# DLRM tower on one core: transforms issued one and a half quads at a time, everything else of PE on column tiles

## What was changed

From quad 5 on, the cycles come in threes of quads. A three is two runs: first the two halves of one quad and the first half of the next, then that one's second half and both halves of the third. After each run of six matmuls come sums, MLP steps and look-ups. The MLP steps of the first two layers are issued as four matmuls on the four column tiles (32 columns of weights each) and no longer as one on the full array, except those at the end of the kernel. `plan_sides` spreads the steps and look-ups over the new cycles (a layer-0 tile's steps by 3 and 2, before by 2 or 3 in every pair of quads), and the planned times of the gathers and the order of ACT's drains follow.

```diff
-CYCLES = [(0,)] + [(at, at + 1) for at in range(1, TOTAL - 1, 2)] + [(TOTAL - 1,)]
+RUNS_FROM = 5
+
+def first_of_three(at):
+    return (at - RUNS_FROM) % 3 == 0
+
+CYCLES = [(0,)] + [(at, at + 1) for at in range(1, RUNS_FROM, 2)]
+for three in range(RUNS_FROM, TOTAL, 3):
+    CYCLES += [(three,), tuple(range(three + 1, min(three + 3, TOTAL)))]
...
+            while steps:
+                at = next(free)
+                runs_left -= 1
+                if layer > 0:
+                    count = 2 if t < CHUNKS - 1 and (first_of_three(at) or layer == 2) else 1
+                elif t < CHUNKS - 1:
+                    count = 3 if first_of_three(at) else 2
+                else:
+                    count = 2 if first_of_three(at) or len(steps) - 1 > 2 * runs_left else 1
+                sides[at] += steps[:count]
+                steps = steps[count:]
+            if layer == 0 and m < len(hots):
+                units = [("hot", hots[m], u) for u in range(UNITS)]
+                while units:
+                    at = next(free)
+                    count = 3 if first_of_three(at) else 2
...
-MADE_AHEAD = (8, 5, 7, 4, 6, 3, 5, 1)
+MADE_AHEAD = (8, 5, 6, 4, 5, 4, 5, 1)
...
+RUN_WORK, SUM_WORK = 1.68, 0.86
...
+            end = max(now + RUN_WORK + SUM_WORK * (1 if first_of_three(at) else 2) + side_work, now + 3 * PRODUCT_WORK)
...
-            def transform(at):
+            def transform(at, halves=(0, 1)):
...
-                for half in range(2):
+                for half in halves:
                     wait(pe, multiplied, 2 * at + half - PAIR_BANKS + 1)
                     for bank, (r, g, _) in enumerate(QUAD[n][2 * half:2 * half + 2]):
                         part = slice(EMB * r, EMB * (r + 1))
                         last = pe.matmul(tps[:, (2 * at + half) % PAIR_BANKS, bank, :], weights[part, n, :],
                                          eT[part, slot_of(t, g), :], start=True, stop=True)
...
-                    last = pe.matmul(banks[out_tile], [w1s, w2s][layer][:, k, m * PART:(m + 1) * PART],
-                                     [zs[:, t % 2, k, :], h1s[:, k % M1, :]][layer], start=k == 0, stop=end)
+                    whole = banks is last_banks
+                    for c in range(1 if whole else Q):
+                        cols = slice(0, PART) if whole else slice(EMB * c, EMB * (c + 1))
+                        last = pe.matmul(banks[out_tile][cols, :], [w1s, w2s][layer][:, k, m * PART:(m + 1) * PART][:, cols],
+                                         [zs[:, t % 2, k, :], h1s[:, k % M1, :]][layer], start=k == 0, stop=end)
...
-                together = len(steps) > 0
-                transform(at)
-                if not together and at > 0:
+                if at < RUNS_FROM:
...
+                if first_of_three(at):
+                    transform(at)
+                    if at + 1 < TOTAL:
+                        transform(at + 1, (0,))
+                else:
+                    transform(at, (1,))
+                    if len(cycle) == 2:
+                        transform(at + 1)
                     reduce(at - 1)
                 for _, t, layer, m, k in steps:
                     mlp(t, between_banks, layer, m, k)
-                look_ups(at)
-                if len(cycle) == 2:
-                    transform(at + 1)
-                if together:
+                for quad in cycle:
+                    look_ups(quad)
+                if first_of_three(at):
                     reduce(at - 1)
-                if len(cycle) == 2:
+                elif len(cycle) == 2:
                     reduce(at)
-                    look_ups(at + 1)
```

More of the change, by code:

```diff
@@ L160, in plan_sides @@
     for t in range(1, CHUNKS):
-        steps = batches(t, [("mlp", t - 1) + step for step in MLP_STEPS])
-        hots = [h for h, (t_, _) in enumerate(HOTS) if t_ == t + 1]
[L163 to L180, removed]
+        cycles = [cycle[0] for cycle in CYCLES if t * QUADS <= cycle[0] < (t + 1) * QUADS]
@@ new lines, in plan_sides @@
+        spare = cycles[-6:-1]
+        if t < CHUNKS - 1 and first_of_three(cycles[0]):
+            cycles = cycles[1:]
+        free = iter(cycles)
+        hots = [h for h, (t_, _) in enumerate(HOTS) if t_ == t + 1]
+        for layer, m in [(layer, m) for layer, (_, outs) in enumerate(LAYERS) for m in range(outs)]:
+            steps = [("mlp", t - 1) + step for step in MLP_STEPS if step[:2] == (layer, m)]
+            runs_left = 4
+            while steps:
[14 more added lines that the diff above has]
+                    count = 3 if first_of_three(at) else 2
+                    sides[at] += units[:count]
+                    units = units[count:]
@@ L181, in plan_sides @@
+    for k, at in enumerate(spare):
+        sides[at].append(("mlp", CHUNKS - 1, 0, 0, k))
     return sides
 UNITS_FROM = 7
-EARLY_AT = (41, 41, 43, 45, 47)
 SIDES = plan_sides()
@@ L208 @@
 LOOK_UPS = plan_look_ups()
-EARLY = [("mlp", CHUNKS - 1, 0, 0, k) for k in range(len(EARLY_AT))]
+EARLY = [("mlp", CHUNKS - 1, 0, 0, k) for k in range(5)]
 def by_scalar(h, u):
@@ L247, in use_of @@
     return ("hot", item[1]) if item[0] == "hot" else ("mlp", item[1], mlp_out(item[2], item[3]))
+STEPS_FROM = min(at for at in SIDES if steps_of(at))
 USES = list(dict.fromkeys([("hot", 0), ("hot", 1)] + [use_of(item) for at in SIDES for item in SIDES[at]]))
@@ L278, in plan_work @@
     for cycle in CYCLES:
[L279 to L283, removed]
+        at = cycle[0]
+        items = [item[0] for quad in cycle for item in SIDES[quad]]
+        side_work = STEP_WORK * items.count("mlp") + UNIT_WORK * items.count("hot")
+        if at < RUNS_FROM:
+            end = max(now + TWO_WORK * len(cycle) / 2 + side_work, now + 2 * len(cycle) * PRODUCT_WORK)
+            begins += [now, end - 3 * PRODUCT_WORK][:len(cycle)]
+            halves += [now + 1.5 * PRODUCT_WORK, now + 2.5 * PRODUCT_WORK, end - PRODUCT_WORK, end][:2 * len(cycle)]
+        else:
+            end = max(now + RUN_WORK + SUM_WORK * (1 if first_of_three(at) else 2) + side_work, now + 3 * PRODUCT_WORK)
+            begins += [now] * (2 if first_of_three(at) else 1)
+            halves += [now + (half + 1.6) * PRODUCT_WORK for half in range(3)]
         now = end
@@ L609, in _ @@
                 at = cycle[0]
-                if at == QUADS + 1:
+                if at == STEPS_FROM:
                     act.wait_ge(mlp_loaded, 16 * 5)
@@ L617, in _ @@
                         make_unit(*unit)
+                looked_up = [h for quad in cycle for h, u, part in LOOK_UPS[quad] if (u, part) == (UNITS - 1, PARTS_OF - 1)]
+                if at < RUNS_FROM or not first_of_three(at):
+                    drain_sums(at - 1)
                 drain_tiles(steps_of(at))
-                drain_sums(at - 1)
+                for h in looked_up:
+                    drain_hot(h)
+                if at >= RUNS_FROM and first_of_three(at):
+                    drain_sums(at - 1)
                 if len(cycle) == 2:
                     drain_sums(at)
-                for kind, *step in [item for quad in cycle for item in SIDES[quad]]:
-                    if kind == "hot" and step[1] == UNITS - 1:
-                        drain_hot(step[0])
                 for unit in units:
@@ L718, in _ @@
         def _(pe):
-            def transform(at):
+            def transform(at, halves=(0, 1)):
                 t, n = divmod(at, QUADS)
-                if t == 0 and n in [a for a, _ in LOADS]:
-                    pe.wait_ge(w_loaded[[a for a, _ in LOADS].index(n)], 16)
-                groups_there(pe, t, n)
-                for half in range(2):
+                if 0 in halves:
+                    if t == 0 and n in [a for a, _ in LOADS]:
+                        pe.wait_ge(w_loaded[[a for a, _ in LOADS].index(n)], 16)
+                    groups_there(pe, t, n)
+                for half in halves:
                     wait(pe, multiplied, 2 * at + half - PAIR_BANKS + 1)
@@ L819, in _ @@
                 steps = steps_of(at)
-                if at == QUADS + 1:
+                if at == STEPS_FROM:
                     pe.wait_ge(mlp_loaded, 16 * 5)
-                together = len(steps) > 0
-                transform(at)
-                if not together and at > 0:
+                if at < RUNS_FROM:
+                    transform(at)
+                    if at > 0:
+                        reduce(at - 1)
+                    look_ups(at)
+                    if len(cycle) == 2:
+                        transform(at + 1)
+                        reduce(at)
+                        look_ups(at + 1)
+                    continue
+                if first_of_three(at):
+                    transform(at)
+                    if at + 1 < TOTAL:
+                        transform(at + 1, (0,))
+                else:
+                    transform(at, (1,))
+                    if len(cycle) == 2:
+                        transform(at + 1)
                     reduce(at - 1)
```

## The computation

```python
e = jnp.stack([tbl_0[ids[:, 0]], ..., tbl_39[ids[:, 39]]], axis=1)   # 2048 x 40 x 32
vi, vj = e[:, _I_IDX, :], e[:, _J_IDX, :]                            # 780 pairs
z = jnp.einsum('bke,kef,bkf->bk', vi, W, vj)
h = jnp.concatenate([z, dense_ctx], axis=1)
h = jnp.maximum(h @ W_top1 + b_top1, 0.0)
h = jnp.maximum(h @ W_top2 + b_top2, 0.0)
y = h @ W_top3
```

## Where the time went without the edit

| what | value |
|---|---|
| time before, median of 3 runs | 763.7 us (760.56 to 767.77) |
| the profiled execution, its own time | 767.75 us |
| its span | 766.0 us, granted PE clock 0.975 |
| PE matmuls busy | 695.9 us, 91% |
| DVE busy | 538.9 us, 70% |
| ACT busy | 255.3 us, 33% |
| POOL busy | 390.5 us, 51% |
| share of the chain that ended last | PE 65%, another core or an unknown queue 13%, DVE 9%, ACT 8% |

### One profiled run, no edit

One profiled execution on the slowest core, in us unless ns is written; L12 is line 12 of the kernel. 1 busy time (PEld: TensorE's weight loads), 2 busy tenths in 40 slices (PEclk: granted clock), 3 DMA queues, 4 the chain that ended last, 5 costly groups with the idle time before them and its releaser, 6 DMA issues.

```text
span 766.0 us, 11627 instructions
## 1 busy us (share of the span) xinstructions
PE 695.9 (91%) x5024; PEld 215.5 (28%) x5024; DVE 538.9 (70%) x515; ACT 255.3 (33%) x190; POOL 390.5 (51%) x407
## 2 busy tenths in 40 slices
PE   3698988898999898989899998989999989999998
PEld 1232222232222222233222322223222222322233
DVE  6686776787777776767577775767778768777830
ACT  3445744765372534444006262720000000010002
POOL 5565565465455465555456565555556556551000
PEclk9899999999999999999899999999999999999999
DMA  7813202012320202110222020200222020201000
GB/s 263 315 38 79 79 10 80 9 39 51 78 54 10 78 11 64 24 38 15 73 52 54 11 52 10 51 12 10 51 52 53 11 51 12 53 11 31 15 1 0
DMA packets 26595, 38.33 MB, mean 50 GB/s; under 512 B 9313, under 2 KB 15857, under 8 KB 26417
## 3 DMA queue, kind: packets, MB, share of 16 engines
q1 hardware_dynamic: 13712, 31.02, 12.4%
q0 software_dynamic: 12800, 6.58, 6.3%
q10 hardware_dynamic: 32, 0.01, 0.0%
HBM read 22.62 MB, written 0.01 MB: 30 GB/s over the span
## 4 chain that ended last, share of the span: by engine, by line
PE 65%; another core or an unknown queue 13%; DVE 9%; ACT 8%; issue 4%; DMA 1%; DVEq 0%; SPq 0%; ACTq 0%
PE tps L729 25%; PE zps L751 19%; PE mlp_ps L802 11%; DVE prods L707 7%; PE mlp_ps L782 7%; PE tps L802 3%; ACT hot L561 3%; ACT hot L564 2%; DVE hot L650 1%; DMA zs<-in_hot_table 1%; ACT eT L579 1%; ACT parts L553 0%; ACT zs L530 0%; DVE eT L657 0%
## 5 line engine op out<-in xcount | busy, mean ns | idle before, releaser
L707 DVE TENSOR_TENSOR prods<-tps,eT 128x1024 f32<-128x1024 f32 x400 | 468.2, 1218 | 182.9 <-PE tps L729 89.0
L514 POOL DMA_INDIRECT rows<-in_table,idx x400 | 389.8, 974 | 305.3 <-DVE prods L707 183.2
L729 PE MATMUL tps<-eT,weights 32*128 32x512 f32 x1600 | 274.1, 648 | 25.1 <-DVE prods L707 15.6
L751 PE MATMUL zps<-prods,select 128*32 128x512 f32 x1600 | 208.0, 617 | 6.1 <-ACT zs L530 3.1
L729 PEld LDWEIGHTS tps<-eT,weights 32*128 32x128 f32 x1600 | 80.1, 185 | 184.3 <-issue 103.8
L782 PE MATMUL mlp_ps<-hot,parts 128*32 128x512 bf16 x1440 | 103.7, 399 | 23.1 <-DVE hot L650 10.3
L564 ACT ACTIVATE hot<-hot,ones 128x2048 bf16<-128x2048 bf16 x51 | 102.1, 2002 | 1.7
L561 ACT ACTIVATE hot<-ids,minus_code 128x2048 bf16<-128x2048 int16 x51 | 101.5, 1990 | 0.0
L802 PE MATMUL mlp_ps<-zs,w1s 128*128 128x512 f32 x182 | 91.5, 626 | 9.7 <-issue 6.1
L530 ACT ACTIVATE zs<-zps 128x512 f32<-128x512 f32 x28 | 16.7, 597 | 199.7 <-PE zps L751 151.0
L751 PEld LDWEIGHTS zps<-prods,select 128*32 128x32 f32 x1600 | 38.2, 109 | 154.3 <-issue 100.3
(11 more groups left out here) (29 smaller groups left out, 49.1 us busy)
## 6 DMA issues: line engine op xcount, KB each, us to landing
ids<-in_hot_ids SPq DMA_DIRECT2D x15, 512.0 KB
eT<-eT SPq DMA_DIRECT2D x38, 192.0 KB
rows<-in_table,idx POOLq DMA_INDIRECT x400
eT<-eT SPq DMA_DIRECT2D x38, 128.0 KB
eT<-eT SPq DMA_DIRECT2D x38, 64.0 KB
zs<-in_hot_table SPq DMA_DIRECT2D x4, 512.0 KB
w1s<-in_w SPq DMA_DIRECT2D x1, 1792.0 KB
weights<-in_wt SPq DMA_DIRECT2D x1, 960.0 KB
```

The source lines that it names most:

```text
L514: pool.indirect_dma_start(rows[:, k % ROW_SLOTS, m * EMB:(m + 1) * EMB], None, table, bass.IndirectOffsetOnAxis(ap=idx[:, g, t, m:m + 1], ...
L707: dve.tensor_tensor(prods[:, at % PROD_SLOTS, 2 * half:2 * half + 2, :], tps[:, (2 * at + half) % PAIR_BANKS, :, :], tiles, ALU.mult).then ...
L729: last = pe.matmul(tps[:, (2 * at + half) % PAIR_BANKS, bank, :], weights[part, n, :], eT[part, slot_of(t, g), :], start=True, stop=True)
L751: last = pe.matmul(zps[EMB * r:EMB * (r + 1), :], select[:, off:off + EMB], prods[:, at % PROD_SLOTS, bank, :], start=kt < KT - 1 and slot ...
```

## Timing with the edit

New time over old: 1.0298, so slower.

The kernel after takes 786.87 us (median of 10 runs, 779.81 to 794.63) where the kernel before takes 763.59 us on the same chip (10 runs, 759.41 to 773.76): ratio 1.0298, 95% interval 1.0256 to 1.034, so 23 us slower. Measured again on a second chip, where the kernel before takes 749.7 us, the kernel after took 776.99 us: ratio 1.0341 (1.0263 to 1.0418). The profiled execution of the kernel after took 783.0 us, with a span of 781.2 us and a granted clock of 0.976 (0.975 before), so in these two profiles the clock has no part in the difference.

The account below looks back on a forecast made before the run. PE was taken to bound chunks 1 to 3, with DVE nearly setting the pace in chunk 0. 763.7 + 20 (net PE work) + 2 (chunk 0) - 6 (fewer bank stops) = about 780 us, 8 times in 10 within 745 to 796 us.

Parts of the forecast that it names:

- The array is filled four times per three quads where it was filled three times: Transforms: each run's third half queues on the first's row tiles, so two fillings per run; 0.85 us added per three quads.
- net +0.41 us per three: Per three quads: 0.85 us for the added filling, less 0.44 us for fewer phase changes.
- A microsecond of PE work is a microsecond of the kernel: Chunks 1 to 3, taken as bound by PE: the net +0.41 us counts in full over 50 threes, +20 us.
- Fewer stops for free banks: PE's idle time ahead of the transforms: about 6 of the 15.6 us spent on DVE may return.
- chunk 0 adds 2: Chunk 0, where DVE nearly sets the pace: the change adds perhaps 2 us.
- Column-tiled steps cost what sums cost: MLP steps on column tiles should cost the same as sums; no term of their own in the sum.
- The rival: Runs: third half overlaps the first two, run near 1.7 us, 0.44 us gained per three, about 738 us; faster by over 1%: 0.24.
- 0.44 us per three quads: PE's phase changes: leaving phases costs about 1.14 us per three quads before, 0.70 us after, so 0.44 us is removed.

## Review

### Why the prediction was right, and where its sum was not

The kernel became slower by 3.0% (763.6 to 786.9 us; forecast 780 us, range 745 to 796). The forecast gave one cause: a run transforms three halves on four row tiles, so the third queues behind the first. That queueing is there and costs time by itself: as much of it, put into the kernel before with nothing else changed, made it slower by 14.6 us. But the main cause that the runs show is the new order of PE's phases as a whole, with the places of steps and look-ups and the column steps in it. With that order kept and whole, evenly spaced quads in place of the runs, so without any extra filling, the kernel took 773.3 us, 1.033 times the kernel before (1.0241 to 1.042), where the whole change gave 1.0341 on the same chip. So the time came out right in part by luck.

**The array is filled four times per three quads where it was filled three times: right.** A run took 1.91 us from start to start against 1.08 us for a whole quad. Over the kernel the transforms without waits grew from 214 to 254 us, PE's own work net by about 28 us (forecast net +0.41 us per three, which over all 65 threes is 27 us). The Trainium skill, TensorE: Matmul & The Clock Gate, section "Part 3: Packing small matmuls — row/col tiling", says that matmuls on different row groups run at the same time but start and end strictly in program order. The trace agrees: a half alone took as long as a quad, and two more matmuls on used row tiles added 0.83 us.

**A microsecond of PE work is a microsecond of the kernel: wrong, this was the step that failed.** The forecast took the net work of chunks 1 to 3 at full price. With 28 us of such queued repeats alone put into the kernel before, it took 1.0195 times as long, 14.6 us for 28 us. PE seemed to wait little for DVE, 15.6 us in the idle time ahead of the transforms. But from start to start the transforms of the kernel before held 69 to 85 us more than they need without waits, part of it inside the busy time of matmuls. These waits can take up new work. So can the clock, which was granted at 0.991 in the profile with the repeats against 0.977 without, by estimate 10 us; how much each took up was not parted.

**Fewer stops for free banks return 6 us, and chunk 0 adds 2: not borne out.** The waits inside the transforms did shrink, by 25 and by 13 us in the two pairs of profiles. But about 12 and 19 us came back as waits in the sums, steps and look-ups between them. Chunk 0 grew by 5 us in the first pair of profiles (182.4 to 187.4 us) and by 11.5 us in the second (177.9 to 189.4 us).

**Column-tiled steps cost what sums cost: right for the phase, wrong for the time.** Two steps took 1.86 us instead of 1.91. Yet with the column steps alone in the kernel before the time rose by a factor of 1.0125 (1.0079 to 1.0171), 9 us. This term was missing from the sum. One suspicion is the 1,356 matmuls and weight loads that the steps add: the instruction queue's DMA grew from 39 to 45 packets, about one for each 256 of PE's instructions. The Trainium skill, Runtime: NRT & Kernel Launch, section "Instruction fetch mechanics", calls crossing such a block "mostly hidden"; no run here tests it. The cause of the 9 us stays open.

**The rival, a run near 1.7 us and a kernel at 738 us, did not come.** A run took 1.91 us. Even with the third half cut to 64 columns, where a run took 1.23 us, the kernel took 765.4 and 767.7 us.

**Why the parts don't add up.** Put in alone, the extra filling costs 14.6 us and the column steps 9.4 us, together 24 us, near the 26 us that the whole change costs by its ratio of 1.0341. That agreement proves nothing, since the new order with column steps and without the filling costs 25 us by itself. Taken out of the kernel after, the filling gives almost nothing back: 3.7 us with whole quads, 9 to 12 us with the third halves cut to an eighth (777.0 to 773.3, 765.4 and 767.7 us). PE had 40 and 90 us less of transforms, and of that 33 and 78 us came back, inside the transforms and in the blocks between them. Set beside the kernel before, the kernel with whole quads has the same fillings, 6 us more inside the transforms and 21 us more in the blocks. With half of DVE's products left out, the kernel after gained some 32 us and the kernel before only 18, so the new order leans harder on DVE. Which part of the order does it (the lumps of three halves for three banks, the order within a cycle, the places of steps and look-ups) was not taken apart and stays open.

### What to carry to other kernels

Count the fillings of the array, not the matmuls: small matmuls side by side are free only while each has a tile to itself, and a group that is not a multiple of the tiles pays for a whole filling; here saving a third of the phase changes was worth 0.44 us per three quads, by estimate from the rows, and the two odd groups cost 0.85. Price PE's phases by the distance between starts, since waits can hide inside the busy time. In a kernel whose engines wait for one another neither added nor removed work counts in full: added work cost half of its length here, and removed work came back as waits. And test a cause from both sides: the part that cost 14.6 us when put in gave back 3.7 us when taken out.

### What the runs showed of the hardware

- Half a quad on two row tiles takes as long as a whole one on four (1.06 and 1.08 us with the change to the next phase), and six matmuls on four row tiles take 1.91 us.
- PE ran at the lower of its two clock levels for 39.5 and 38.6 us in all in the first profiles of the kernels before and after (mean granted clock 0.975 and 0.976). In the kernel with shortened third halves, in which PE waited most, it was 58 us (0.962, against 0.980 for the kernel after beside it: 0.018 x 766 = 14 us of full clock, into which a part of its saved work went). In the kernel with repeated fillings it was 14.4 us (0.991). Why was not tried.
- DVE can start late on transforms that PE has long begun: 3.93 us after their start in one case of the kernel before (598.40 to 602.33), against 1.18 us in another (606.52 to 607.70), with no releaser named. In the kernel before, 49 of the 88 products that DVE stood idle for, outside the quads that bring a new group or a mixed copy, began more than 1.5 us after the start of their transforms.
- A matmul on column tiles with 128 rows costs one filling (0.86 us) like one on the whole array, at four times the instructions.
